# A four-batch decoder layer on one core: third buffers for the fronts, another order of the head, and the last FFN in the decay banks

## The chip, the cores and the metric

The kernel runs on one core of one Trainium2 chip. The metric is the device time of one execution in microseconds. TensorE multiplies and transposes, VectorE, ScalarE and GpSimd work elementwise, SyncE issues the DMAs. PSUM has eight banks of 128 x 512 floats; TensorE writes only there.

## What is computed

Four batches of 256 tokens, 256 features each. A selective-scan mixer, an attention with given context, and a feed-forward network with two LoRA experts a token:

```python
x = x + mamba(layernorm(x))     # 512 channels, 16 states, 4 taps, int8-like quantising
x = x + xattn(ctx, layernorm(x))
x = x + ffn(layernorm(x))       # 704 wide, top 2 of 8 experts, rank 16

# mamba
x, z = split(x @ W_in.T);  x = quant(x)
u = quant(silu(conv(x) + conv_b))
dt_in, B, C = split(u @ W_x.T)
dt = softplus(dt_in @ W_dt.T + dt_bias)
h[t] = exp(dt*A) * h[t-1] + dt*u * B       # for each channel and state
y = (sum_n h*C + D*u) * silu(z);  y = fwht(y) @ W_out.T
```

Everything is float32; products of already quantised values are done in three bfloat16 parts.

## The kernel before

Channels lie on the partitions, four tiles of 128. The scan has 128 steps of 128 x 512 elements: 32 for each batch, a step being one channel tile and two states over 256 tokens. The last batch is cut into two units of 128 tokens (unit 3 and unit 4), 16 steps each with four states; units 0, 1 and 2 are batches 0, 1 and 2. For each step ScalarE makes the decays into PSUM (`decays`, L1019, two banks in turn), GpSimd the input (`scan_input`, L1212, three buffers), VectorE scans (`scan`, L1461), TensorE turns groups of states (`turn_h`, L651, two banks), and VectorE weighs a turned state with C and adds it up (`weigh`, L1472).

Around the scan of batch b lie its *front* (functions `f_...`: norm, input projections `f_proj_x` and `f_proj_z`, clip, quantising, convolution, Silu, `f_u`, `f_xproj`, `f_split`, `f_dtproj`, softplus, `f_dt`, `f_dtu`) and, for each unit, its *rest* (`o_...`: output of the mixer; `a_...`: attention; `n_...`: norm; `g_...`: router; `ffn_...`). An FFN has six tiles f of 128 rows. For each there is a base product (`ffn_base`, L765) and two LoRA halves (`ffn_lora`, L779); ScalarE takes the tanh and a copy (L1100, L1103), VectorE gates (`ffn_gate`, L1610), GpSimd multiplies and sums (`ffn_pair`, L1246 to L1254); then `ffn_ranks` (L790), `ffn_down` (L803), `ffn_down_lora` (L811) and the output sum `e_out` (L1628). Tiles with even f use bank work2, odd f work3, for every unit.

Every engine runs an in-order program. What stands where is set by one clock of *beats*, eight for each scan step: the tables `AT_F0` to `AT_F3` and `AT_R0` to `AT_R4` give every piece of a front or rest its beat, for each engine apart, and the block for an engine goes through the beats and writes what is due. Data order is kept by semaphores: a piece waits until its inputs are there and its buffer is read out. `take(bank, events)` makes TensorE wait for the readers that the bank had last. The head of the program, ahead of the first scan, is batch 0's front, which uses banks of its own (`head`: x in work1 and work2, z in work0 and work3, the convolution in work3 and h_t0), and the preparation of weights (`setup_...`, `split_wx`, `hadamard4`, `hadamard_out`, `rank_turn`).

Buffers that a front fills and a rest reads, `zs` (gate), `u_t` (quantised input) and `c_t` (C), are double: `f_gate`, `f_u` and `f_ccopy` of batch b wait for the rest of batch b - 2.

Of the kernel before, what the change touches and what calls it, by code (L numbers as in the profile page):

```python
# [19 lines left out]
BF16 = mybir.dt.bfloat16  # L20
# [61 lines left out]
    "act.f_ccopy": (491,), "act.f_abs": (489, 490), "act.f_exp": (489, 490), "act.f_softplus": (491,),
    "dve.f_clip": (481, 482), "dve.f_conv": (483, 485), "dve.f_silu": (484, 485), "dve.f_uclip": (484, 485),
    "dve.f_gate": (483, 485), "dve.f_dt": (486, 486), "dve.f_dtu": (486, 486), "pool.f_rstd": (480,),
    "dve.f_stats": (480,), "sp.x_load": (580,), "sp.b_store": (692,),
# [3 lines left out]
    "act.f_split": (640,), "act.f_softplus": (728,), "pe.f_proj_z": (636, 676), "act.f_xcopy": (464, 520),  # L89
    "dve.f_dtu": (741, 756), "pe.f_turn": (428,), "act.f_exp": (704, 720), "act.f_vtanh": (536, 568),  # L90
    "act.f_abs": (704, 720), "pool.f_rstd": (420,), "act.f_tap": (464, 464, 520, 520), "pe.f_proj_x": (444, 460),
    "act.f_xn_copy": (440,), "dve.f_gate": (652, 696), "pe.f_cturn": (748,), "pe.f_conv": (516, 557),
    "act.f_u": (584, 624), "dve.f_stats": (408,), "act.f_q": (464, 520), "sp.x_load": (480,),
    "dve.f_silu": (548, 600), "sp.b_store": (696,), "pe.f_dtproj": (636, 724), "act.f_ztanh": (641, 680),
    "dve.f_clip": (456, 512), "dve.f_dt": (736, 740), "pe.f_xproj": (628, 628), "act.f_norm": (416,),
    "act.f_ccopy": (736,), "dve.f_conv": (528, 576), "dve.f_uclip": (577, 620),
# [3 lines left out]
    "dve.f_stats": (476,), "act.f_tap": (536, 537, 544, 552), "act.f_u": (584, 601), "pe.f_conv": (532, 580),  # L100
    "dve.f_silu": (576, 592), "pe.f_proj_x": (508, 516), "act.f_ccopy": (728,), "dve.f_clip": (520, 528),
    "act.f_exp": (680, 697), "act.f_softplus": (712,), "dve.f_uclip": (577, 596), "pool.f_rstd": (484,),
    "pe.f_turn": (500,), "act.f_abs": (672, 696), "act.f_xn_copy": (512,), "pe.f_proj_z": (588, 660),
    "act.f_norm": (504,), "act.f_vtanh": (560, 592), "sp.b_store": (628,), "pe.f_dtproj": (636, 684),
    "act.f_ztanh": (600, 664), "sp.x_load": (568,), "act.f_xcopy": (528, 537), "dve.f_dtu": (724, 728),
    "pe.f_xproj": (604, 628), "act.f_q": (529, 538), "pe.f_cturn": (724,), "act.f_split": (632,),
    "dve.f_conv": (552, 588), "dve.f_gate": (604, 668), "dve.f_dt": (724, 724),
# [3 lines left out]
    "pool.ffn_pair": (492, 492, 500, 500, 500, 516, 532, 540, 564, 581, 581, 596), "pool.hot_e": (582,),  # L111
    "dve.p_mask": (657,), "pe.ffn_down": (660, 668, 676, 676), "dve.a_mask": (368,), "pe.o_turn": (302, 316),
    "act.a_probs": (376,), "pe.a_scores": (348,), "pool.a_rstd": (364,), "pool.p_sum": (668,),
    "pool.hot_diff": (468,), "pool.n_rstd": (388,), "dve.g_weights": (456,), "dve.g_hcopy": (460,),
    "pe.ffn_base": (404, 428, 494, 500, 548, 564), "pe.g_lora": (452,),
    "pe.ffn_lora": (469, 476, 493, 493, 494, 501, 509, 516, 548, 564, 565, 581), "pool.o_gate": (332, 332),
    "act.ffn_act": (473, 473, 482, 496, 505, 513, 528, 529, 561, 576, 584, 592), "pe.o_proj": (332,),
    "pe.ffn_down_lora": (676,), "dve.a_x2": (376,), "pe.n_turn": (404,), "act.n_norm": (392,), "act.a_qk": (60,),
    "pe.ffn_ranks": (644, 644, 644), "dve.g_hot": (452,), "sp.store": (784,), "dve.e_out": (688,), "pe.a_qk": (53,),
# [1660 lines left out]
```

## Time and profile before

| | |
|---|---|
| time, median of three runs | 416.14 us (415.66 to 417.71) |
| the profiled execution | 416.82 us |
| its span, first to last instruction | 415.0 us |
| mean granted TensorE clock | 0.909 of full speed |
| busy: TensorE, VectorE | 344.2 us (83%), 348.9 us (84%) |
| busy: ScalarE, GpSimd | 253.0 us (61%), 281.9 us (68%) |
| 128 scans, 120 weighings on VectorE | 154.7 us, 87.6 us |
| 128 scan inputs on GpSimd | 162.7 us |

The span is what the trace shows; the time of an execution has a little around it. Busy shares are means over the whole span, and the stages differ.

### The profile page before, as it was taken

Reading aid. Unit: us, or ns where it says so; the run is one execution under the profiler, and the core shown is the slowest. Engines: PE = TensorE matmul, PEld = TensorE weight load, DVE = VectorE, ACT = ScalarE, POOL = GpSimd, SP = SyncE. Lnnn points to the kernel's source line nnn. Section 1 sums busy time; section 2 is a strip of 40 time slices with the busy share of each in tenths; the row PEclk is TensorE's granted clock in tenths of the full one; section 3 lists DMA queues with packets and bytes.
Section 4 is the critical chain, followed back from the end, with each engine's and each line's share of the span. In section 5 each row is a group of like instructions: output and inputs, shape, how many; then the busy total and the mean of one; then the engine's idle time right before and its main releaser. Section 6 shows DMA issues by size and latency. Waiting matters only on the chain. (4 is left out here: it accounts for less than half of the span.)

```text
span 415.0 us, 6681 instructions
## 1 busy us (share of the span) xinstructions
PE 344.2 (83%) x1850; PEld 269.9 (65%) x1850; DVE 348.9 (84%) x584; ACT 253.0 (61%) x650; POOL 281.9 (68%) x360
## 2 busy tenths in 40 slices
PE   6886876386777788799979988788899999999986
PEld 3764644264455576488866766676658787688885
DVE  7944899999999999999999999899979989655221
ACT  3759878656654466788754695776664773205131
POOL 1703676476576475689997664799988899726564
PEclk9997988558689598989999997999989999999999
DMA  7921011111002111010102010110100000000000
GB/s 280 408 103 49 27 51 27 51 53 51 25 0 57 46 28 51 1 25 28 28 25 61 18 37 29 39 50 8 47 28 25 26 2 1 2 0 28 1 14 13
DMA packets 12500, 19.13 MB, mean 46 GB/s; under 512 B 1072, under 2 KB 8688, under 8 KB 12208
## 3 DMA queue, kind: packets, MB, share of 16 engines
q1 hardware_dynamic: 12464, 18.71, 13.8%
q8 instruction: 15, 0.25, 0.2%
q14 instruction: 21, 0.17, 0.1%
HBM read 17.59 MB, written 1.11 MB: 45 GB/s over the span
## 5 line engine op out<-in xcount | busy, mean ns | idle before, releaser
L1212 POOL TENSOR_TENSOR bu<-b_rep,dtu 128x512 f32<-128x512 f32 x128 | 162.7, 1277 | 82.6 <-DVE h L1461 63.5
L1019 ACT ACTIVATE decay<-dt,small 128x255 f32<-128x255 f32 (+1 forms) x320 | 122.6, 424 | 64.5 <-DVE h L1461 64.1
L1461 DVE TENSOR_TENSOR_SCAN h<-decay,bu 128x512 f32<-128x512 f32 x128 | 154.7, 1211 | 1.8 <-issue 0.9
L651 PE MATMUL h_t<-small,h 128*128 128x128 f32 x512 | 83.5, 297 | 36.8 <-DVE acc L1472 33.4
L651 PEld LDWEIGHTS h_t<-small,h 128*128 128x128 f32 x512 | 63.3, 152 | 56.8 <-DVE h L1461 31.5
L1472 DVE SCALAR_TENSOR_TENSOR acc<-h_t,c_t,acc 128x512 f32<-128x512 f32 x120 | 87.6, 730 | 4.6 <-PE h_t L651 4.3
L765 PE MATMUL work<-xf_t,ffn 128*128 128x256 f32 (+1 forms) x240 | 47.0, 340 | 1.2 <-ACT xf_t L1063 0.7
L1246 POOL TENSOR_TENSOR aw<-hg,h 128x256 f32<-128x256 f32 (+1 forms) x60 | 37.9, 637 | 9.8 <-DVE hg L1610 6.3
L765 PEld LDWEIGHTS work<-xf_t,ffn 128*128 128x128 f32 x240 | 37.9, 191 | 5.7 <-ACT xf_t L1063 1.3
L1610 DVE SCALAR_TENSOR_TENSOR hg<-ht,work 128x256 f32<-128x256 f32 (+1 forms) x60 | 21.4, 359 | 21.0 <-ACT h L1103 16.4
L582 PE MATMUL work<-xn_t,w_in 128*128 128x256 f32 x128 | 34.8, 425 | 4.6 <-DVE dt L1442 3.8
L1100 ACT ACTIVATE ht<-work 128x256 f32<-128x256 f32 (+1 forms) x60 | 20.1, 334 | 23.6 <-PE work L779 23.3
L582 PEld LDWEIGHTS work<-xn_t,w_in 128*128 128x128 f32 x128 | 26.6, 215 | 9.7 <-DVE dt L1442 4.3
L779 PE MATMUL work<-xad,ffn 128*128 128x256 f32 (+1 forms) x120 | 27.9, 358 | 4.7 <-DVE hg L1610 2.5
L779 PE MATMUL work<-xa,ffn 128*128 128x256 f32 (+1 forms) x120 | 25.5, 339 | 1.9 <-DVE xa L1593 1.9
L779 PEld LDWEIGHTS work<-xad,ffn 128*128 128x128 f32 x120 | 19.8, 199 | 8.1 <-issue 6.5
L790 PE MATMUL work<-aw,ffn 128*128 128x512 f32 (+1 forms) x60 | 23.6, 532 | 0.0
L803 PE MATMUL work<-ffn,aws 128*128 128x256 f32 x96 | 23.1, 380 | 0.0
L779 PEld LDWEIGHTS work<-xa,ffn 128*128 128x128 f32 x120 | 19.4, 191 | 4.0 <-DVE xa L1593 2.5
L1103 ACT ACTIVATE h<-work 128x256 f32<-128x256 f32 (+1 forms) x60 | 20.1, 335 | 0.9 <-POOL aw L1246 0.8
L601 PE MATMUL work<-q,conv_d 128*128 128x256 bf16 x126 | 18.3, 310 | 2.6 <-DVE dt_abs L1408 1.5
L1252 POOL TENSOR_TENSOR aws<-aw,e_rep 128x256 f32<-128x256 f32 (+1 forms) x30 | 18.6, 618 | 2.4
(161 smaller groups left out, 495.1 us busy)
## 6 DMA issues: line engine op xcount, KB each, us to landing
b_rep<-b_rows SPq DMA_DIRECT2D x32, 256.0 KB, 3.3
ffn<-in_ffn SPq DMA_DIRECT2D x1, 3912.0 KB, 14.0
x_t<-in_x SPq DMA_DIRECT2D x4, 256.0 KB, 3.4
w_in<-in_w_in SPq DMA_DIRECT2D x1, 1024.0 KB, 5.6
x_res<-in_x SPq DMA_DIRECT2D x4, 256.0 KB, 2.9
out<-x SPq DMA_DIRECT2D x3, 256.0 KB, 2.1
...
```

Source lines behind the costliest of these rows:

```text
L582: last = mm(pair(bank, j), w_in[:, k, c * P:c * P + P], xn_t[:, k, :], start=(k == 0), stop=(k == DK - 1))
L651: last = turn(h_t[k % 2][:, c * P:c * P + P], h[:, (4 * g + c) % HRING, m * P:m * P + P], ident[:, :])
L765: mm(pair(bank, o)[:, cols], w[:, k, f * P:f * P + P], xf_t[:, k, cols], start=(k == 0 and o == 0), stop=False, skip_group_check=True)
L779: last = mm(pair(bank, o)[:, cols], lb[:, f * P:f * P + P], (xad if i else xa1)[:, o, cols], start=False, stop=True, skip_group_check=True)
L790: last = mm(pair(ffn_ps[0])[:, :, cols], la2[:, f, :], aw[:, f, :, cols], start=(f == 0), stop=(f == FT - 1))
L803: mm(pair(ffn_ps[1], a), aws[:, f, a * P:a * P + P], w2[:, f, :], start=(i == 0 and f == 0), stop=False, skip_group_check=True)
L1019: last = go(bank[:, j, 1:], dt[b % 2][:, c, cols][:, 1:], ACT.Exp, scale=a_log[:, c, n + j:n + j + 1])
L1212: made = tt(into, blocks_of(b_rep[:, g % BRING, :], blocks), dtu[b % 2][:, c:c + 1, cols].to_broadcast([P, blocks, cols.stop - cols.start] ...
L1246: tt(aw[:, f, i, cols], hg[:, j % 2, cols], h3[:, j % 2, cols], ALU.mult).then_inc(s["h_act"], 1)
L1461: ve.tensor_tensor_scan(h[:, k % HRING, :], decay[k % 2][:, :], bu[:, k % 3, :], 0.0, ALU.mult, ALU.add).then_inc(s["scanned"], 1)
L1472: stt(out=dst, in0=src, scalar=c, in1=dst, op0=ALU.mult, op1=ALU.add).then_inc(s["weighed"], 1)
L1610: stt(out=hg[:, j % 2, cols], in0=ht[:, j % 2, cols], scalar=1.0, in1=pair(ffn_ps[f % 2], 0)[:, cols], op0=ALU.add, op1=ALU.mult).then_inc ...
```

## The change

It has four parts.

1. `zs`, `u_t` and `c_t` become triple, and the three waits go to batch b - 3. `f_dt` and `f_dtu` get an explicit wait for the last reader of the double `dt` and `dtu`.
2. The FFN of unit 4 uses the two decay banks instead of work2 and work3, and its base products wait for the last scan.
3. In batch 0 the positive part of the softplus (`dt_pos`) is computed on VectorE (`f_pos`) instead of ScalarE. `f_split` writes `dt_in` ahead of `bc_t`. `hadamard4` waits for `wx_lo`.
4. All tables of beats are new.

```diff
-        zs = [sb(f"zs{i}", [P, CT, T]) for i in range(2)]
-        u_t = [sb(f"u{i}", [P, CT, T], BF16) for i in range(2)]
+        zs = [sb(f"zs{i}", [P, CT, T]) for i in range(3)]
+        u_t = [sb(f"u{i}", [P, CT, T], BF16) for i in range(3)]
...
+        def ffn_bank(u, i):
+
+            return decay[i] if u == UNITS - 1 else ffn_ps[i]
...
                 pe.wait_ge(s["n_xft"], u + 1)
-                bank, n = ffn_ps[f % 2], 2 * FT * u + 4 * (f // 2) + f % 2 + 1
+                if u == UNITS - 1:
+                    pe.wait_ge(s["scanned"], STEP_ALL)
+                bank, n = ffn_bank(u, f % 2), 2 * FT * u + 4 * (f // 2) + f % 2 + 1
                 take(bank, ("h_copy", n), ("h_gate", n))
...
                 act.wait_ge(s["f_uclip"], 2 * b + i + 1)
-                if b >= 2:
-                    act.wait_ge(s["o_skip"], 2 * (last_unit(b - 2) + 1))
-                go(u_t[b % 2][:, 2 * i:2 * i + 2, :], v[:, 2 * i:2 * i + 2, :], ACT.Identity,
+                if b >= 3:
+                    act.wait_ge(s["o_skip"], 2 * (last_unit(b - 3) + 1))
+                go(u_t[b % 3][:, 2 * i:2 * i + 2, :], v[:, 2 * i:2 * i + 2, :], ACT.Identity,
                    bias=magic[:, 1:2]).then_inc(s["f_u"], 1)
...
-                go(bc_t[:, :], pair(bank, 1)[0:2 * NS, :], ACT.Copy).then_inc(s["f_b"], 1)
                 go(dt_in[:, :], pair(bank, 0), ACT.Copy, scale=QS).then_inc(s["f_dtin"], 1)
+                go(bc_t[:, :], pair(bank, 1)[0:2 * NS, :], ACT.Copy).then_inc(s["f_b"], 1)
...
+            def f_pos(b, i):
+
+                dve.wait_ge(s["f_abs"], 2 * b + i + 1)
+                dve.wait_ge(s["f_u"], 2 * b + 2)
+                for j in range(2):
+                    c = 2 * i + j
+                    last = ts(dt_pos[:, c, :], pair(front_bank(b, "dt", i), j), dt_bias[:, c:c + 1], 0.0, ALU.add,
+                              ALU.max)
+                last.then_inc(s["f_pos"], 1)
...
 AT_F0 = {
-    "pe.f_xproj": (482, 482), "pe.f_cturn": (484,), "pe.f_dtproj": (483, 484), "act.f_norm": (480,),
+    "pe.f_xproj": (482, 482), "pe.f_cturn": (483,), "pe.f_dtproj": (482, 482), "act.f_norm": (480,),
```

TensorE in the head, before the change: batch 0's x projections (work1, work2), a z projection (work0), the convolutions (work3, h_t0), the other z projection (work3), batch 1's transposes, then the first `f_xproj` product.

```order
L582 MATMUL work1<-xn_t,w_in 128x256 x4
L582 MATMUL work2<-xn_t,w_in 128x256 x4
L582 MATMUL work0<-xn_t,w_in 128x256 x4
L601 MATMUL work3<-q,conv_d 128x256 x18
L601 MATMUL h_t0<-q,conv_d 128x256 x18
L582 MATMUL work3<-xn_t,w_in 128x256 x4
L572 MATMUL work0<-small,x_t 128x128 x4
L620 MATMUL h_t1<-u0,w_x3_0 128x256
```

The same place now.

```order
L586 MATMUL work1<-xn_t,w_in 128x256 x4
L586 MATMUL work2<-xn_t,w_in 128x256 x4
L586 MATMUL work0<-xn_t,w_in 128x256 x4
L586 MATMUL work3<-xn_t,w_in 128x256 x4
L605 MATMUL work3<-q,conv_d 128x256 x18
L605 MATMUL h_t0<-q,conv_d 128x256 x18
L576 MATMUL work0<-small,x_t 128x128 x4
L738 MATMUL work0<-small,ffn 128x128
L624 MATMUL h_t1<-u0,w_x3_0 128x256
```

The second z projection has moved ahead of the convolutions, whose first one uses the same bank, and `rank_turn` (work0 from ffn) has come in ahead of `f_xproj`.

TensorE near the end, before: unit 4's third pair of tiles (f = 4 and 5) and what follows it.

```order
L765 MATMUL work2<-xf_t,ffn 128x128 x4
L779 MATMUL work2<-xa1,ffn 128x128 x2
L765 MATMUL work3<-xf_t,ffn 128x128 x4
L779 MATMUL work3<-xa1,ffn 128x128 x2
L779 MATMUL work2<-xad,ffn 128x128 x2
L779 MATMUL work3<-xad,ffn 128x128 x2
L790 MATMUL work2<-aw,ffn 128x2x128 x4
L803 MATMUL work3<-ffn,aws 128x256 x3
```

The same place now.

```order
L771 MATMUL decay0<-xf_t,ffn 128x128 x4
L785 MATMUL decay0<-xa1,ffn 128x128 x2
L771 MATMUL decay1<-xf_t,ffn 128x128 x4
L785 MATMUL decay1<-xa1,ffn 128x128 x2
L785 MATMUL decay0<-xad,ffn 128x128 x2
L796 MATMUL work2<-aw,ffn 128x2x128 x2
L785 MATMUL decay1<-xad,ffn 128x128 x2
L796 MATMUL decay0<-aw,ffn 128x2x128 x4
L809 MATMUL decay1<-ffn,aws 128x256 x3
L796 MATMUL decay0<-aw,ffn 128x2x128 x2
L817 MATMUL work3<-ffn,ht 128x256
```

Unit 4's products go to the decay banks, and two `ffn_ranks` and the last `ffn_down_lora` of unit 3 (work2, work3) stand among them; unit 3 used to be finished before unit 4's first base product.

## Rows read from the trace of the kernel before

**Rows 1.** Busy time by stage; columns in the first line, counts in brackets.

```profile
core 0: us, PE busy (x) PEld busy (x) DVE busy (x) ACT busy (x) POOL busy (x), PEclk, DMA share, GB/s
39.53:75.00 35.47, 26.48 (x144) 19.23 (x143) 32.13 (x37) 29.92 (x65) 23.81 (x19) 0.84 0.11 31
75.00:300.00 225.00, 182.37 (x956) 142.77 (x957) 219.09 (x333) 149.11 (x371) 165.52 (x176) 0.88 0.12 35
300.00:350.20 50.20, 48.31 (x242) 37.59 (x241) 45.29 (x84) 31.51 (x103) 44.62 (x70) 0.97 0.06 17
350.20:372.70 22.50, 21.71 (x108) 15.82 (x107) 14.43 (x40) 4.01 (x13) 12.53 (x22) 1.00 0.00 1
372.70:393.50 20.80, 19.37 (x141) 17.80 (x141) 8.15 (x32) 7.21 (x30) 13.61 (x32) 1.00 0.04 14
393.50:412.40 18.90, 17.19 (x123) 15.58 (x121) 4.37 (x14) 5.35 (x24) 11.13 (x25) 1.00 0.02 8
412.40:415.00 2.60, 0.00 (x0) 0.00 (x0) 0.48 (x1) 0.00 (x0) 0.00 (x0) 0.91 0.15 50
```

**Rows 2.** Timeline of TensorE, head: start, duration, operation, idle before.

```profile
14.18 2.14 PE L601 MATMUL work<-q,conv_d 128*128 128x256 bf16 x18
...
24.01 2.88 PE L620 MATMUL h_t<-u,w_x 128*128 128x256 bf16 x24 [1.66 <-ACT u L952]
26.83 1.99 PE L561 MATMUL work<-aw,had 128*128 128x256 f32 x8
...
30.82 1.89 PE L582 MATMUL work<-xn_t,w_in 128*128 128x256 f32 x8
36.56 6.63 PE L582 MATMUL work<-xn_t,w_in 128*128 128x256 f32 x16 [3.85 <-DVE dt L1442]
```

**Rows 3.** Timeline of ScalarE, head.

```profile
28.86 0.60 ACT L896 ACTIVATE w_oh<-work 128x512 f32<-128x512 f32 x1 [0.27 <-PE work L561]
...
32.39 0.87 ACT L981 ACTIVATE v<-work,small 128x256 f32<-128x256 f32 x2
...
35.18 1.12 ACT L994 ACTIVATE work<-dt_abs 128x512 f32<-128x512 f32 x2
```

**Rows 4.** Timeline of VectorE, head.

```profile
11.86 2.50 DVE L1372 TENSOR_TENSOR h<-h,w_x 128x576 f32<-128x576 f32 x2
...
35.81 1.29 DVE L1442 TENSOR_TENSOR dt<-work,v 128x512 f32<-128x512 f32 x2 [9.70 <-ACT work L994]
...
39.53 1.22 DVE L1461 TENSOR_TENSOR_SCAN h<-decay,bu 128x512 f32<-128x512 f32 x1 [0.63 <-POOL bu L1212]
```

**Rows 5.** Two single microseconds of the head, columns as in rows 1.

```profile
34.00:35.00 1.00, 0.00 (x0) 0.00 (x0) 0.00 (x0) 1.00 (x1) 0.00 (x0) 1.00 0.00 0
...
36.00:37.00 1.00, 0.44 (x1) 0.44 (x2) 1.00 (x2) 0.98 (x2) 0.00 (x0) 0.50 0.00 0
```

**Rows 6.** Timeline of GpSimd, the first scan inputs.

```profile
37.84 6.48 POOL L1212 TENSOR_TENSOR bu<-b_rep,dtu 128x512 f32<-128x512 f32 x5 [18.95 <-DVE dtu L1449]
```

**Rows 7.** Timeline of VectorE, long waits and unit 3's attention.

```profile
308.68 0.75 DVE L1472 SCALAR_TENSOR_TENSOR acc<-h_t,c_t,acc 128x512 f32<-128x512 f32 x1 [2.26 <-PE h_t L651]
...
341.92 0.42 DVE L1610 SCALAR_TENSOR_TENSOR hg<-ht,work 128x256 f32<-128x256 f32 x1 [1.38 <-ACT ht L1100]
...
346.93 0.46 DVE L1506 SCALAR_TENSOR_TENSOR work<-x,a_mv,work 128x256 f32<-128x256 f32 x1
...
347.96 0.42 DVE L1516 SCALAR_TENSOR_TENSOR work<-masked,work 128x256 f32<-128x256 uint8 x1
348.41 0.42 DVE L1517 TENSOR_REDUCE a_mx<-work 128x1 f32<-128x256 f32 x1
```

**Rows 8.** Timeline of TensorE, unit 4's FFN: the two second LoRA halves.

```profile
396.14 0.61 PE L779 MATMUL work<-xad,ffn 128*128 128x128 f32 x4
397.31 0.68 PE L779 MATMUL work<-xad,ffn 128*128 128x128 f32 x4 [0.56 <-ACT h L1103]
```

**Rows 9.** Two ten-microsecond windows of the middle, columns as in rows 1.

```profile
180.00:190.00 10.00, 10.00 (x56) 8.82 (x55) 9.49 (x14) 7.99 (x22) 9.54 (x11) 1.00 0.01 2
...
200.00:210.00 10.00, 10.00 (x67) 8.92 (x66) 10.00 (x17) 7.57 (x19) 9.84 (x11) 1.00 0.12 29
```

More of the change, by code:

```diff
@@ L82 @@
[L82 to L85, printed above, removed]
+    "pe.f_proj_x": (480, 480), "pe.f_turn": (480,), "pe.f_conv": (481, 481), "pe.f_proj_z": (480, 480),
+    "pe.f_xproj": (482, 482), "pe.f_cturn": (483,), "pe.f_dtproj": (482, 482), "act.f_norm": (480,),
@@ new lines @@
+    "act.f_xn_copy": (480,), "act.f_xcopy": (481, 481), "act.f_q": (481, 481), "act.f_tap": (482, 483, 483, 483),
+    "act.f_vtanh": (484, 485), "act.f_ztanh": (481, 482), "act.f_u": (485, 485), "act.f_split": (486,),
+    "act.f_ccopy": (487,), "act.f_abs": (486, 486), "act.f_exp": (486, 486), "act.f_softplus": (487,),
+    "dve.f_clip": (481, 481), "dve.f_conv": (483, 485), "dve.f_silu": (484, 486), "dve.f_uclip": (485, 486),
+    "dve.f_gate": (482, 482), "dve.f_pos": (486, 486), "dve.f_dt": (486, 486), "dve.f_dtu": (486, 486),
@@ L86 @@
+    "pool.f_rstd": (480,), "dve.f_stats": (480,), "sp.x_load": (580,), "sp.b_store": (692,),
 }
 AT_F2 = {
[L89 to L96, printed above, removed]
+    "act.f_split": (648,), "act.f_softplus": (728,), "pe.f_proj_z": (652, 684), "act.f_xcopy": (512, 520),
+    "dve.f_dtu": (737, 737), "pe.f_turn": (484,), "act.f_exp": (704, 720), "act.f_vtanh": (564, 608),
@@ L97 @@
+    "act.f_ccopy": (792,), "dve.f_conv": (552, 569), "dve.f_uclip": (568, 612),
 }
 AT_F3 = {
[L100 to L107, printed above, removed]
+    "dve.f_stats": (432,), "act.f_tap": (552, 552, 585, 585), "act.f_u": (584, 608), "pe.f_conv": (548, 588),
+    "dve.f_silu": (568, 600), "pe.f_proj_x": (492, 572), "act.f_ccopy": (696,), "dve.f_clip": (496, 578),
@@ L108 @@
+    "dve.f_conv": (560, 596), "dve.f_gate": (560, 600), "dve.f_dt": (668, 692),
 }
 AT_R0 = {
[L111 to L119, printed above, removed]
@@ new lines @@
+    "pe.ffn_down_lora": (719,), "dve.a_x2": (384,), "pe.n_turn": (412,), "act.n_norm": (400,), "act.a_qk": (184,),
+    "pe.ffn_ranks": (676, 676, 676), "dve.g_hot": (433,), "sp.store": (784,), "dve.e_out": (728,), "pe.a_qk": (124,),
+    "sp.res_load": (296,), "dve.o_skip": (304, 312), "pe.g_logits": (428,), "act.n_copy": (424,),
+    "act.g_ecopy": (475,), "dve.g_select": (464,), "pe.g_turn_hot": (452,), "pe.g_turn_e": (484,),
+    "act.g_exp": (440,), "dve.o_x1": (336,), "dve.a_stats": (340,), "dve.a_gate": (344,), "dve.n_stats": (388,),
@@ L137 @@
[L137 to L139 removed]
+    "pe.a_qk": (204,), "pe.o_proj": (324,), "pe.g_logits": (404,), "pe.g_lora": (412,), "pe.g_turn_hot": (412,),
+    "pe.g_turn_e": (420,), "pe.ffn_base": (388, 429, 445, 452, 485, 500),
@@ new lines @@
+    "dve.ffn_gate": (428, 441, 444, 456, 460, 465, 481, 496, 500, 509, 516, 524), "dve.g_weights": (516,),
+    "dve.p_mask": (556,), "dve.e_out": (559,), "pool.n_rstd": (356,), "pe.a_scores": (340,), "act.a_qk": (200,),
+    "act.n_norm": (376,), "pe.n_turn": (380,), "dve.g_hcopy": (416,), "pool.hot_e": (436,), "dve.g_hot": (412,),
+    "dve.a_stats": (340,), "dve.a_x2": (356,), "dve.n_stats": (357,), "pool.hot_diff": (420,), "sp.store": (768,),
+    "dve.a_mask": (348,), "dve.a_gate": (344,), "sp.res_load": (348,), "pe.o_turn": (300, 316),
@@ L172 @@
+    "dve.p_mask": (312,), "dve.e_out": (313,),
 }
 AT_F1 = {
[L175 to L179 removed]
@@ L199 @@
+    "dve.p_mask": (636,), "dve.e_out": (681,),
 }
@@ L619, in f_xproj @@
                     for part in w_x3:
-                        last = mm(pair(bank, j)[0:m, :], part[:, k, j * P:j * P + m], u_t[b % 2][:, k, :],
+                        last = mm(pair(bank, j)[0:m, :], part[:, k, j * P:j * P + m], u_t[b % 3][:, k, :],
                                   start=(n == 0), stop=(n == 3 * CT - 1))
```

200 lines of the change are left out of this document (105 added, 95 removed).

## The prediction, made before the changed kernel had run

> **What bounds the kernel now.** I read the windows by stage first. They split the 415.0 us span into a head of 39.53 us, a scan phase up to the end of the last scan at 350.20, and a tail [rows 1]. In the scan phase VectorE sets the pace: it is busy 32.13 of 35.47 us, then 219.09 of 225.00, then 45.29 of 50.20. Those leave 3.3, 5.9 and 4.9 us idle, 14.2 us in all. GpSimd is close behind only at the end of that phase, with 44.62 of 50.20. In the tail TensorE is the bound: 21.71 of 22.50 us, 19.37 of 20.80, 17.19 of 18.90. After it there are 2.60 us for the last output sum and its store. So the change can gain in three ways: an earlier first scan, less VectorE work or idle time ahead of the last scan, and fewer TensorE waits behind it.
>
> The three timelines of the head show how the first scan comes about. TensorE waits 1.66 us for `u` and starts `f_xproj` at 24.01; it then does the Hadamard product (1.99 us) before `f_dtproj` [rows 2]. ScalarE copies that product (0.60 us twice) and does two Relu pairs (0.87 us each) before the logarithm at 35.18 [rows 3]. VectorE's `dt` follows at 35.81, the first scan at 39.53 [rows 4].
>
> **Head.** Removed from ScalarE ahead of the logarithm: two Relu pairs and two Hadamard copies, 2 x 0.87 + 2 x 0.60 = 2.9 us; removed from TensorE ahead of `f_dtproj`: 1.99 us. They overlap in part. I follow the new order from the end of `f_xproj`: `dt_in` 0.4, one `f_dtproj` 1.0, two Abs pairs 1.7, two Exp 1.3, `c_t` 0.24, table load 1.28: 5.9 us, with handovers 6.1. Before, it was 35.18 - 26.83 = 8.35. That is 2.2 us saved. The four `f_pos` operations now on VectorE run beside Exp, where VectorE is idle, and cost nothing; were they late, 0.8 us.
>
> Against that, `f_xproj` starts later. The second `f_proj_z` now stands ahead of the first convolution and shares its bank, work3. Its gate must be read out first, and on VectorE it waits behind both clips and `setup_wx` (2.50 us [rows 4]). The second clip can run at 12.6, `setup_wx` from 14.2 to 16.7, the two gates to 17.95, so the first convolution starts at 18.0 instead of 14.18 [rows 2] and the second at 20.1. The masks (2.49 us), `setup_wx_low` (1.78) and three operations of 0.7 us then lie between the first convolution and the second `f_uclip`. I get `u` complete at 26.8 and `f_xproj` at 26.85, 2.8 us later. `rank_turn` stands in front of it and needs the big weight load, which was issued at 10.32 and takes 14.0 us: 24.3, so it is hidden. Net: +0.6 us for the first scan.
>
> TensorE's wait ahead of `f_xproj` grows from 1.66 us to about 4 (22.8 to 26.85, broken by one small transpose). In this trace TensorE fell silent at 32.7 and the granted clock read 1.00 in the second from 34, but 0.50 (1.2 of 2.4 GHz) in the one from 36, and eight matmuls then took 3.3 us where they take 1.8 [rows 2, 5]. At that level `f_xproj` (2.88) costs 2.9 us more. I give this an even chance and book half, +1.4. The bounds of the head term are +0.6 and +3.5; I take **+2.0**. The Trainium skill, TensorE: Matmul & The Clock Gate, Part 1, says the gate has just two states, half rate when TensorE has been idle and full rate when busy. The trace agrees; by that rule alone the whole 2.9 us would be paid.
>
> **Scan phase.** The third buffers remove waits of `f_u`, `f_gate` and `f_ccopy` on the rest of batch b - 2. The trace names none of these among VectorE's long waits, so by themselves they are worth nothing here; what counts is the order they allow. (a) The rest of unit 3 is put off: its `a_stats`, `a_gate` and `a_mask` now stand behind the last scan. That takes 0.42 + 0.18 + 0.46 + 0.42 + 0.42 + 0.16 = 2.1 us off VectorE ahead of it; one FFN gate more (0.40) stands ahead: **-1.7** [rows 7]. (b) The first scans now follow each other with one front operation between them, and batch 1's gates and Silu come later. Scans alone are paced by GpSimd's inputs, 6.48 us for five [rows 6], 1.3 each, against 1.15 on VectorE. Eight of them lose 1.0 us, and the second clip waits some 0.5. That is 1.5 us idle where the trace has 3.3: **-1.8**; bounds 0 and -3. (c) Elsewhere VectorE's longest waits are 2.26 us for a turned state and 1.38 for a tanh [rows 7]; the new order has waits of the same kinds at other places. GpSimd gets three FFN operations more ahead of the last scan (3 x 0.8) and one `a_rstd` less (0.85), +1.5 us beside a free share of 5.6. I take 0; bounds -4 (half of the 10.8 us idle after 75 gone, less some) and +4. The last scan ends at 350.2 + 2.0 - 1.7 - 1.8 = 348.7.
>
> **Tail.** The tail's TensorE work is the same but for one `ffn_lora` (0.87) that now precedes the last scan. I walked the new order against the durations of the same operations in the trace. Unit 3's router chain ends later: its normalisation waits on GpSimd behind all of unit 2's FFN, 9.9 us of operations after the last scan input. TensorE has 8.5 us of turns, ranks and one down product to do meanwhile, then the second down product, which waits for that same FFN at about +7.9: covered by 0.6 us. Unit 2 is finished 19.4 us after the last scan; the same work took 21.2 before (22.5 less what unit 4 had had). Then come 35.7 us of matmuls.
>
> Units 3 and 4 before: for each pair of FFN tiles 3.58 us of matmuls and a 0.56 us wait of the last `ffn_lora` for ScalarE and VectorE, which with its slow restart makes a period of 4.37, 0.79 lost; five times, one of which is shown [rows 8]. With unit 4 in the decay banks its two later pairs have unit 3's `ffn_ranks` (0.86) between the two `ffn_lora`, its first pair unit 3's `ffn_down`, and unit 3's last pair is mixed with unit 4's router. Four of five waits go, 3.2 us. Some small waits of unit 4's attention chain come instead (0.2, 0.35, 0.5, 0.45, 0.4 by the walk), about as many as at 373 to 377 before. From the last scan to the last matmul: 19.4 + 35.7 + 1.9 = 57.0, with 0.6 for handovers I did not count 57.6, where it was 62.2: **-4.6**. Bounds: -2 (two waits gone) and -6 (the idle 1.7 + 1.4 + 0.8 of the tail and the 0.87, and the rest of the ratio between the counted and the pipelined matmuls). Two output sums now end together and the second stands behind the first: **+0.5**.
>
> **Sum.** 415.0 + 2.0 - 3.5 - 4.1 = 409.4 of span. The profiled execution took 416.82, 1.8 us more than its span, and is 0.7 above the median of 416.14: 409.4 + 1.8 - 0.7 = 410.5. I say **410**.
>
> **Rivals.**
> - Slow head (413.5): the clock falls ahead of `f_xproj`, the first scan comes 3.5 us later, and the early idle time stays. For it: rows 5. Against: the gap is broken by a transpose. 410.5 + 1.5 + 1.8 = 413.8. Chance 0.20.
> - Nothing moves (416): the tail is work-bound and the waits only change places; TensorE is already busy 0.92 or more of each tail window [rows 1]. Then -0.87 in the tail, +0.6 in the head. Chance 0.12.
> - Slower (419): TensorE becomes the bound in the middle. From 180 to 210 it is busy 10.00, 9.58 and 10.00 of 10 (the first and the last in [rows 9]), and the order moves pieces of the later fronts there: one projection is 1.8 us, a convolution 2.1, `f_xproj` 2.9. Turned states then come late and VectorE waits for them, microsecond for microsecond. It decides once more than about 6 us of such work is added to that stretch; with 8.7 us (two projections, a convolution, `f_xproj`), 410.5 + 8.7 = 419. Against: the order shows the same pieces within two or three scan steps of where they stood. Chance 0.08.
> - Larger gain (405.5): half the idle time after 75 us goes too. Chance 0.05.
> - My forecast (407.5 to 412.5): 0.55.
>
> **Range.** 405.5 to 415.5 leaves out most of the slower case and a part of no change. A run of this kernel is told from no change at about 0.5%, 2.1 us: 414.1 and 418.2. Faster: 0.55 + 0.05 + 0.16 of the slow head + 0.04 = 0.80; same 0.12; slower 0.08.
>
> **What would show it.** First scan at 40.1 (clock kept) or 43 (clock lost); a granted clock under 1 in the windows from 25 to 30; the last scan ending 62 us (before 64.8) ahead of the end of the span or less; TensorE waits of 0.56 us in the FFN once, not five times; VectorE idle in the first 35 us of the scan phase near 1.5 us. I am wrong if the last scan ends later than 350, or if TensorE waits more than 1 us for unit 2's second down product or unit 3's `n_turn`.

## The result and the profile after

The changed kernel takes **405.1 us** (median of five, 404.2 to 407.42) against 415.66 us (414.97 to 417.71) of the kernel before on the same chip: ratio 0.9739, interval 0.9702 to 0.9777. Forecast were 410 and 405.5 to 415.5. The direction was right, the gain of 10.6 us was nearly twice the 5.7 forecast, and the time lies 0.4 us below the range. That last distance is inside the scatter (a later round of the same kernel had a median of 405.92); the size of the gain is not: the interval makes it 9.3 to 12.4 us. The ratios here and below leave out executions more than 1.5% above the fastest of the same kernel: four of e2's twelve, one each of e8 and e13, and three of e15's six, whose median with all six is 407.3 us.

The profiled execution, the slowest of the five (407.42 us), has a span of 405.6 us at a mean granted clock of 0.928 (before 415.0 and 0.909). I cut both spans at the same scans: first scan, scan 16, scan 64, scan 96, end of the last scan, end of the span. Windows of the kernel before, columns as in [rows 1]:

```profile
39.53:71.86 32.33, 24.95 (x138) 18.30 (x138) 29.07 (x33) 26.81 (x62) 22.06 (x18) 0.85 0.12 34
71.86:184.97 113.11, 83.02 (x410) 62.60 (x409) 110.42 (x163) 73.10 (x163) 73.46 (x72) 0.77 0.13 36
184.97:267.02 82.05, 72.92 (x406) 58.33 (x405) 79.97 (x126) 56.34 (x139) 61.96 (x63) 0.96 0.11 33
267.02:350.20 83.18, 76.27 (x393) 60.36 (x392) 77.06 (x132) 54.29 (x176) 76.47 (x114) 0.98 0.08 23
```

The same windows of the changed kernel, and its tail:

```profile
43.44:72.03 28.59, 20.66 (x110) 15.44 (x109) 28.46 (x33) 22.14 (x48) 21.43 (x18) 0.76 0.13 38
72.03:183.24 111.21, 81.99 (x440) 63.20 (x438) 110.04 (x162) 78.13 (x177) 73.01 (x70) 0.85 0.12 37
183.24:264.99 81.75, 73.19 (x415) 58.55 (x414) 81.39 (x128) 57.91 (x144) 64.24 (x68) 1.00 0.12 33
264.99:345.83 80.84, 72.86 (x383) 57.97 (x382) 75.13 (x126) 53.23 (x172) 75.59 (x111) 1.00 0.08 24
345.83:405.60 59.77, 56.10 (x366) 48.76 (x364) 28.44 (x92) 17.43 (x68) 36.40 (x79) 1.00 0.03 10
```

The first scan starts 3.9 us later (43.44 against 39.53), and still the last one ends 4.4 us earlier (345.83 against 350.20): the five stages give +3.9, -3.7, -1.9, -0.3, -2.3, and the tail -5.0. VectorE's idle time ahead of the last scan is 7.4 us where it was 14.1; in steps 0 to 16 it fell from 3.3 to 0.1. (Idle is the length of a window less VectorE's busy time.)

The head, TensorE, in answer to [rows 2]:

```profile
10.62 9.16 PE L586 MATMUL work<-xn_t,w_in 128*128 128x256 f32 x32 [0.78 <-ACT xn_t L920]
...
29.16 4.13 PE L624 MATMUL h_t<-u,w_x 128*128 128x256 bf16 x24 [2.17 <-ACT u L958]
33.81 1.97 PE L645 MATMUL work<-dt_in,w_dt 128*128 128x256 f32 x8 [0.52 <-issue]
```

Single stretches of it, columns as in [rows 1]: the granted clock is 0.50 from 8 to between 14 and 15 and again around 30, so that `f_xproj` takes 4.13 us where it took 2.88. Ahead of both, one small GpSimd operation of batch 0's norm took 1.29 us; it took 0.19 in the kernel before.

```profile
8.00:12.00 4.00, 2.46 (x7) 1.89 (x8) 3.25 (x3) 1.93 (x5) 0.00 (x0) 0.50 0.84 317
12.00:16.00 4.00, 4.00 (x14) 3.27 (x13) 0.69 (x1) 0.72 (x1) 0.00 (x0) 0.66 1.12 347
28.00:32.00 4.00, 2.84 (x14) 1.84 (x15) 0.26 (x1) 0.78 (x2) 2.55 (x2) 0.57 0.02 4
```

```profile
6.20 1.29 POOL L1199 TENSOR_TENSOR f_nb<-f_nb,f_rs 128x2 f32<-128x2 f32 x1
```

All of TensorE's waits behind the last scan (us in total, times, longest), before:

```profile
PE work L779 <- ACT h L1103: 2.2, 4, 0.6
PE work L779 <- DVE hg L1610: 0.8, 2, 0.6
PE h_t L651 <- DVE acc L1472: 0.4, 2, 0.2
PE work L716 <- ACT xf_t L1063: 0.2, 1, 0.2
```

and after:

```profile
PE work L785 <- ACT h L1111: 0.6, 1, 0.6
PE work L771 <- DVE hg L1632: 0.5, 2, 0.3
```

The timeline of TensorE, a pair of unit 4's tiles in the decay banks with unit 3's ranks between the two second LoRA halves, in answer to [rows 8]. No wait is left in front of the second half:

```profile
394.55 0.61 PE L785 MATMUL decay<-xa,ffn 128*128 128x128 f32 x4
395.00 0.61 PE L785 MATMUL decay<-xad,ffn 128*128 128x128 f32 x4
395.44 1.03 PE L796 MATMUL work<-aw,ffn 128*128 128x256 f32 x4
396.31 0.61 PE L785 MATMUL decay<-xad,ffn 128*128 128x128 f32 x4
```

### The profile page after: what moved, and what is told of

It reads as the page before. It is cut to its first block and busy times, and to the rows that moved or that the text cites. A ratio compares the mean times of both kernels' runs of the same rounds, so it can differ in the third digit from the quotient of the medians.

```text
span 405.6 us, 6682 instructions
## 1 busy us (share of the span) xinstructions
PE 335.7 (83%) x1850; PEld 266.1 (66%) x1850; DVE 348.0 (86%) x588; ACT 252.0 (62%) x646; POOL 282.1 (70%) x360
## 3 DMA queue, kind: packets, MB, share of 16 engines
q1 hardware_dynamic: 12464, 18.71, 14.1%
## 5 line engine op out<-in xcount | busy, mean ns | idle before, releaser
L771 PE MATMUL work<-xf_t,ffn 128*128 128x256 f32 (+1 forms) x192 | 41.3, 359 | 1.9 <-DVE hg L1632 1.5
L771 PEld LDWEIGHTS work<-xf_t,ffn 128*128 128x128 f32 x192 | 32.0, 190 | 7.7 <-issue 4.6
L1108 ACT ACTIVATE ht<-work 128x256 f32<-128x256 f32 (+1 forms) x48 | 16.8, 350 | 18.4 <-PE work L785 18.1
L785 PE MATMUL work<-xad,ffn 128*128 128x256 f32 (+1 forms) x96 | 22.9, 360 | 3.8 <-DVE hg L1632 3.2
L1632 DVE SCALAR_TENSOR_TENSOR hg<-ht,work 128x256 f32<-128x256 f32 (+1 forms) x48 | 17.8, 376 | 6.3 <-ACT h L1111 5.7
L785 PE MATMUL work<-xa,ffn 128*128 128x256 f32 (+1 forms) x96 | 21.9, 356 | 1.3 <-DVE xa L1615 1.3
L785 PEld LDWEIGHTS work<-xad,ffn 128*128 128x128 f32 x96 | 15.9, 190 | 7.7 <-issue 6.4
L809 PE MATMUL work<-ffn,aws 128*128 128x256 f32 x84 | 20.2, 380 | 0.0
L1263 POOL TENSOR_TENSOR aws<-aws,aw 128x256 f32<-128x256 f32 (+1 forms) x30 | 18.5, 618 | 2.4
L796 PE MATMUL work<-aw,ffn 128*128 128x512 f32 (+1 forms) x48 | 19.6, 542 | 0.0
```

Of the source, the lines that this page charges most:

```text
L771: mm(pair(bank, o)[:, cols], w[:, k, f * P:f * P + P], xf_t[:, k, cols], start=(k == 0 and o == 0), stop=False, skip_group_check=True)
L785: last = mm(pair(bank, o)[:, cols], lb[:, f * P:f * P + P], (xad if i else xa1)[:, o, cols], start=False, stop=True, skip_group_check=True)
L796: last = mm(pair(ffn_bank(u, 0))[:, :, cols], la2[:, f, :], aw[:, f, :, cols], start=(f == 0), stop=(f == FT - 1))
L809: mm(pair(ffn_bank(u, 1), a), aws[:, f, a * P:a * P + P], w2[:, f, :], start=(i == 0 and f == 0), stop=False, skip_group_check=True)
```

## The experiments

Each ratio is to the kernel before, run on the same chip in the same rounds, with its 95% interval.

### The changed kernel again (e1, e15)

No edit, two further profiles.

> The changed kernel once more, nothing edited. In its first profile the first scan stands at 43.44 us, 3.9 later than before, with the granted clock at 0.50 from 8 to 15 us and again around 29 to 31. Theory (part of that is chance: one GpSimd operation of 1.29 us where it took 0.19 before, and a clock fall that follows from the longer gap): the first scan stands between 40.0 and 42.5 in this profile, with the span at about 403.5. Rival (the order itself gives 43.4): first scan at 43.2 to 43.7 again, span 405.6. In both the last scan ends about 302.4 us after the first one starts, and 59.8 us ahead of the end of the span.

> The changed kernel again, beside e14. Theory (chance moves the clock falls, not the work): first scan between 38.5 and 43.5, steps 0 to 16 between 28.6 and 31.3, steps 64 to 96 either 81.8 or up to 86.5, tail 59.8; 0.974 of before. Rival (the first profile of the changed kernel was an odd one): 38.5 and 86.5 as in the second.

Measured: 0.974 (0.9685 to 0.9796) and 0.9696 (0.9637 to 0.9755). e1's first scan stands at 38.49 us and e15's at 39.98, the last one ends at 346.33 and 344.08, the spans are 406.2 and 403.9. So 43.44 was no property of the order, and the theory of e1 was right in kind but too small in size, since 38.49 is below its range; its other statement, 302.4 us from the first scan to the end of the last, failed (307.84). The windows of e1 at steps 64 to 96, and of e15 there:

```profile
178.44:264.98 86.54, 78.95 (x415) 63.13 (x414) 81.68 (x128) 57.88 (x144) 64.34 (x68) 0.92 0.11 32
```

```profile
179.95:262.98 83.03, 74.53 (x415) 59.68 (x414) 81.47 (x128) 57.93 (x144) 64.24 (x68) 0.98 0.11 33
```

The three profiles have the same instructions with 0.4, 1.6 and 4.9 us of idle time at clocks of 1.00, 0.98 and 0.92. In e1 the clock was at 0.50 from 235.5 to 249.2, behind pauses of 1.55 and 0.49 us; in the windows shown TensorE had no pause itself, and VectorE waited for router products:

```profile
236.00:240.00 4.00, 4.00 (x13) 3.07 (x12) 3.70 (x5) 2.08 (x6) 2.49 (x3) 0.50 0.00 0
240.00:244.00 4.00, 4.00 (x18) 3.58 (x17) 1.53 (x6) 0.55 (x3) 0.49 (x1) 0.50 0.22 66
```

```profile
DVE lg L1570 <- PE work L720: 2.7, 1, 2.7
DVE hot_t L1598 <- PE work L747: 1.5, 1, 1.5
```

The head of e1, TensorE, with the clock at 1.00 throughout:

```profile
8.95 7.15 PE L586 MATMUL work<-xn_t,w_in 128*128 128x256 f32 x32 [0.78 <-ACT xn_t L920]
...
25.01 0.33 PE L738 MATMUL work<-small,ffn 128*128 128x128 f32 x1 [2.79 <-DMA ffn<-in_ffn]
25.46 2.88 PE L624 MATMUL h_t<-u,w_x 128*128 128x256 bf16 x24
```

The 4.95 us between the two heads (43.44 and 38.49) can be read off: the projections start 1.67 later in the first profile (behind the long GpSimd operation), take 2.01 longer, and `f_xproj` takes 1.25 longer.

One order gives a head between 38.5 and 43.4 and steps 64 to 96 between 81.8 and 86.5. This chance is worth about as much as the whole gain that I had forecast.

### Third buffers alone, decay banks alone (e2, e3)

One line of each; `u_t` and `c_t` go the same way, and both runs have the explicit waits of `f_dt` and `f_dtu`.

```diff
-        zs = [sb(f"zs{i}", [P, CT, T]) for i in range(2)]
+        zs = [sb(f"zs{i}", [P, CT, T]) for i in range(3)]
```

> The kernel before with the three third buffers alone (waits on batch b - 3, and the two explicit waits of dt and dtu), every table, bank and line of the head as before. Theory (no wait on a double buffer was ever reached; what counts is the order): 415.7 us, within 0.3%, VectorE idle 14 us in the scan phase as before. Rival (the waits on the rest of batch b - 2 were the hidden cause of idle time in the middle): 6 us less, 409.5, with VectorE idle 7 to 8 us.

```diff
+            return decay[i] if u == UNITS - 1 else ffn_ps[i]
```

> The kernel before with unit 4's FFN in the decay banks alone, every table as before. Theory (the five waits of 0.56 us in front of the second LoRA half are waits for ScalarE and VectorE, so only other work between the products removes them): 415.7 us, within 0.3%, the waits still there, 64.8 us from the last scan to the end. Rival (the banks hold the products up): the waits go, 3.2 us, 412.5, 61.6 us from the last scan to the end.

Measured: 1.0033 (0.9994 to 1.0071) and 0.9992 (0.9956 to 1.0027). Neither is worth anything by itself. Both profiles have 64.8 us behind the last scan. (e2's profile is of its fastest execution, 413.36 against a median of 418.38, and its idle time of 10.7 us up to the last scan is not to be read as a gain.) Their steps 0 to 16 keep the old order, and show how far one order's profiles differ there: 3.2 us of idle time in e2, 2.3 in e3, 3.3 in the kernel before.

```profile
39.98:71.26 31.28, 23.87 (x137) 17.81 (x136) 28.96 (x33) 26.70 (x62) 22.15 (x18) 0.87 0.12 35
```

### More wake-up products (e4)

```diff
-WAKE = 13
+WAKE = 20
```

> The changed kernel with 20 blank matmuls at the very start instead of 13, so that TensorE is busy up to about 7.3 us. Theory (the gap of 2.99 us after the 13 blank ones lets the granted clock fall to 0.50 from 8 to 15 us, and the slow x and z projections, 9.16 us for 32, delay all of the head): the clock reads 1.00 from 8 to 15, the 32 projections take about 7.3 us and the first scan comes 1.5 to 2.5 us earlier than in the changed kernel run beside it; 403.0 us against 405.1. Rival (the head waits for VectorE's gates, setup_wx and masks all the same): projections shorter, the first scan within 0.5 us, time within 0.2%. Second rival (the 7 further matmuls delay the first transposes): later by 0.5 us.

Measured: 0.9736 (0.9687 to 0.9785), no different from the changed kernel (0.974). The projections took 7.14 us at full clock, but the fall came at `f_xproj` instead (4.51 us), and the first scan at 40.13.

### Parts of the tables (e5, e6, e16)

e5 is the kernel before with the new `AT_R2` to `AT_R4` and the decay banks. e6 is the changed kernel with the old `AT_R1` to `AT_R4` and without the decay banks. The two are no complements, as e6's text has it: the new `AT_R1` is in neither. e16, the changed kernel with the old `AT_R1`, is the two put together.

> The kernel before with the tail part alone: the tables AT_R2, AT_R3 and AT_R4 of the change and unit 4's FFN in the decay banks, with double buffers and the old head and fronts. Theory (the tail gain stands by itself: unit 4's FFN mixed with the end of unit 3's removes waits between the LoRA halves, and three attention pieces go behind the last scan): 59.8 us from the last scan to the end of the span, where it was 64.8; the last scan ends about 2 us earlier, at 348; first scan unchanged at 39.5 to 40; in all 0.983 of before, some 410 against 417. Rival (the tail gains only because the fronts are out of the way earlier): 62 us or more behind the last scan, 0.99 or above.

> The complement: the changed kernel with AT_R1, AT_R2, AT_R3 and AT_R4 of before and unit 4's FFN in work2 and work3; the new head, triple buffers, AT_F1 to AT_F3 and AT_R0 stay. Theory (the two halves add up): steps 0 to 16 take 28.6 us with 0.1 idle where before took 32.3 with 3.3 idle, and 64.8 us lie behind the last scan as before; 0.990 of before, some 413 against 417. Rival (the whole gain of the first steps is given back in steps 64 to 127, which keep their old rests): 0.998 or above. Second rival (the fronts carry most of the gain): 0.98.

> The changed kernel with the table AT_R1 of before (unit 1's rest), all else as changed. Theory (the moved rests of units 2 to 4 need the room that the new fronts leave, above all AT_F3): tail 59.8, steps 96 to 127 in 81 to 82 us, steps 64 to 96 longer by up to 5 because unit 1's rest stands where it did; 0.975 to 0.99 of before. Rival (they need unit 1's rest out of the way): steps 96 to 127 above 90 us as in the run with the tail part alone, and 1.00 or more.

Measured: 1.0337 (1.0302 to 1.0372), 1.0161 (1.012 to 1.0202) and 1.0348 (1.0296 to 1.0401). None of the theories foresaw that each part alone is slower than the kernel before; only the rivals leave room for it (0.99, 0.998 and 1.00 or more). The tails came as promised, 59.8 us in e5 and e16 and 64.9 in e6. So did steps 0 to 16 of e16 (28.6 us); those of e6 took 30.2 with 1.8 idle, with a clock fall from 39.5 to 43.0. The loss is in the steps between. Windows of e5, e6 and e16, steps 64 to 96 and 96 to 127:

```profile
185.87:271.37 85.50, 73.12 (x406) 58.23 (x405) 79.42 (x126) 56.51 (x139) 62.01 (x63) 0.96 0.11 32
271.37:369.71 98.34, 82.52 (x394) 63.67 (x393) 76.99 (x126) 53.71 (x173) 77.47 (x114) 0.91 0.07 20
```

```profile
184.08:275.73 91.65, 77.61 (x404) 61.19 (x403) 81.28 (x127) 56.66 (x140) 63.53 (x66) 0.91 0.10 30
275.73:358.36 82.63, 75.09 (x397) 60.18 (x396) 77.67 (x132) 54.51 (x178) 76.24 (x114) 1.00 0.08 23
```

```profile
180.03:271.19 91.16, 75.87 (x403) 59.83 (x402) 81.40 (x128) 56.72 (x140) 63.62 (x66) 0.93 0.10 30
271.19:369.27 98.08, 82.91 (x396) 64.30 (x395) 76.52 (x126) 54.02 (x175) 76.49 (x112) 0.91 0.07 20
```

VectorE's work in a stage differs by less than 3 us; its idle time is 21.4 and 21.6 us in the last stage of e5 and e16 (6.1 before, 5.7 after), and 10.4 and 9.8 in steps 64 to 96 of e6 and e16 (2.1 before, 0.4 after). e16 differs from the changed kernel in `AT_R1` alone, and lies 9.4 us above it in one stage and 17.2 in the next. The 9.4 go with new fronts and the old rest of unit 1 (e6 has them too, e5 does not), the 17.2 with the new rests of units 2 to 4 and the old one of unit 1 (e5 has them too, e6 does not). So its rival was right: the new fronts and the tail tables both need unit 1's rest at its new place. It is not TensorE's work that bounds those stages: TensorE is busy 82.91 of 98.08 us in the longest, and VectorE waits for TensorE, ScalarE and GpSimd in turn. A piece in the wrong place holds its whole engine up, as here on ScalarE in e16, in front of FFN and decay operations (VectorE stands still for 3.88 us behind it):

```profile
312.15 0.83 ACT L1045 ACTIVATE qk<-work,att 64x256 f32<-64x256 f32 x2 [5.80 <-PE work L666]
312.88 0.37 ACT L1108 ACTIVATE ht<-work 128x256 f32<-128x256 f32 x1
```

Which of the moved pieces is the decisive one I did not separate, and the new `AT_R1` alone in the kernel before was not run.

### GpSimd beside VectorE in the head (e7, e10)

e7 takes a line out of the changed kernel, e10 puts it into the kernel before:

```diff
                 pool.wait_ge(s["ld_out"], 16)
-                pool.wait_ge(s["wx_lo"], 1)
                 tmp = yd
```

> The changed kernel without the one new wait of hadamard4 on wx_lo, so that GpSimd does its four passes over the output weights as soon as these are loaded, from about 11 us, and beside VectorE's setup_wx. Theory (in the kernel before, setup_wx took 2.50 us and setup_wx_low 1.78 for two operations each because GpSimd worked beside them; in the changed one they take 0.86 and 0.88 because it does not): setup_wx takes 2.0 to 2.6 us again, u is complete and f_xproj starts 1 to 2 us later than in the changed kernel, and the first scan with it. Time 0.2 to 0.4% above the changed kernel, which runs from run to run may hide; the profile decides. Rival (they got faster by their new place or layout): both stay below 0.9 us.

> The kernel before with one line of the change: hadamard4 waits for wx_lo. Theory (VectorE's setup_wx and setup_wx_low, 2.50 and 1.78 us for two operations each, are stretched by GpSimd's passes beside them): they take 0.86 and 0.88, the second clip, the second convolution and u come 1 to 1.6 us earlier, and the first scan at 38 to 39 instead of 39.5. Rival (masks or hadamard_out pay for it, since GpSimd's passes now fall beside the masks and the product waits for them): the masks take above 4 us instead of 2.49 and the first scan stays at 39.5 or comes later.

Measured: 0.9851 (0.9806 to 0.9895), against 0.974 of the changed kernel; and 1.008 (1.005 to 1.011). e7 cost more than the 0.2 to 0.4% forecast, and its theory failed in the place: `hadamard4` came at 18.15, behind GpSimd's norm of batch 1, so it did not meet `setup_wx` (0.86 us still) but met the masks. `f_xproj` started at 30.37, 3.4 us later than in e15, and the first scan at 44.89:

```profile
16.05 0.86 DVE L1380 TENSOR_TENSOR h<-h,w_x 128x576 f32<-128x576 f32 x2
...
19.26 5.80 DVE L1394 TENSOR_TENSOR masked<-aws 128x512 uint8<-128x512 uint8 x4
```

5.80 us for four operations that take 2.49 without GpSimd beside them. In e10 the two `setup_wx` pieces do fall to 0.88 and 0.89:

```profile
11.93 0.88 DVE L1373 TENSOR_TENSOR h<-h,w_x 128x576 f32<-128x576 f32 x2
```

but the first scan comes at 44.47. Neither text had the reason: in that order GpSimd's norm of batch 1 stands behind `hadamard4`, ScalarE waits for it, and the tanh of batch 0's second convolution is queued behind that wait, so that VectorE is held 4.44 us:

```profile
22.31 1.09 ACT L902 ACTIVATE x_t<-x_t,f_nb,f_rs 128x256 f32<-128x256 f32 x2 [3.52 <-POOL f_nb L1191]
```

```profile
24.53 0.69 DVE L1430 SCALAR_TENSOR_TENSOR v<-h_t,v 128x512 f32<-128x512 f32 x1 [4.44 <-ACT h_t L945]
```

### The positive part back on ScalarE (e12)

The line in `f_abs`; VectorE's `f_pos` is no longer issued.

```diff
-                for j in range(2) if b else ():
+                for j in range(2):
```

> The changed kernel with batch 0's positive part back on ScalarE: two operations of 0.87 us in each of the two f_abs pieces, all else as changed. Theory (they stand in front of the logarithm again): the logarithm starts 1.7 us later after the end of f_xproj, some 7.9 us instead of 6.1, and the first scan comes 1.7 us later if the clock does the same as in the changed kernel. Rival (VectorE's or TensorE's part was later anyway): no change in that distance.

Measured: 0.9789 (0.9749 to 0.983). From the end of `f_xproj` to the logarithm e12 needs 37.96 - 30.84 = 7.1 us, the changed kernel 39.09 - 33.29 = 5.8: 1.3 us for the move, where 1.7 were expected. TensorE's gap in front of the first scan grows with it from 2.53 to 3.85 us, and in this profile the clock fell there (38.0 to 44.8); steps 0 to 16 had 2.8 us of idle time. The first scan stands at 42.31, but `f_xproj` was slow in this profile too (5.39 us).

### Holding the clock with blank products (e8, e9, e11, e13, e14)

```diff
                 take(f_ps, ("rank_col", 1))
+                fill(f_ps, 9)
                 pe.wait_ge(s["ld_ffn"], 16)
...
                 bank = front_bank(b, "z", i)
+                if b == 1 and i == 0:
+                    fill(h_t[1], 11)
```

`fill` issues blank matmuls; the first one has the `take` line, which shows as context, moved ahead of the wait. The first edit is in e8, e11 and e14 (e8 has also seven in `n_turn` of unit 1), the second in e14, and with 16 and in the kernel before in e13. e11 has 20 wake-up products at the start, e14 has 18. In e9 (16, kernel before) and e11 (11) the products stood ahead of `f_proj_x` of batch 1 instead.

> The changed kernel with blank matmuls of 128x128 by 128x512 in two TensorE gaps: 9 ahead of rank_turn (the gap of 2.8 us in front of f_xproj) and 7 ahead of the turns of unit 1's normalised input (a gap of 1.6 us near 233 us, in which the granted clock had fallen from 235.8 to 250 in one of the three profiles of this order and in the one with 20 wake-up products). Theory (a clock fall is what makes steps 64 to 96 take 86.5 us with 4.9 idle instead of 81.8 with 0.4, and another one makes f_xproj take 4.1 to 4.5 us instead of 2.9): with the gaps filled both stay at 1.00: first scan at 38.5 to 39, steps 64 to 96 in 82 us, span 401 to 402. Rival (the fall comes from something else than these gaps): 86.5 again and 405 to 406. Second rival (the blank products delay turned states): steps 64 to 96 above 83 with the clock at 1.00.

> The kernel before with 16 blank matmuls (3.4 us) in TensorE's gap of 3.85 us between batch 1's two x projections, ahead of the first scan. Theory (a part of the idle time of steps 0 to 16 comes from the granted clock of 0.50 between 36 and 42.5, which stretches batch 1's projection and convolution): the clock stays at 1.00 there, steps 0 to 16 take 30.3 to 31 us with 1.5 to 2 idle where before had 32.3 with 3.3. Rival (it is the order of VectorE alone): 32.3 and 3.3 again with the clock at 1.00.

> The changed kernel with 20 wake-up products, 9 blank ones ahead of rank_turn and 11 in the gap of 2.53 us between batch 1's two x projections. Theory (the clock falls of the head and of the first steps follow these gaps): 1.00 in every microsecond up to 45, first scan at 38.5 to 39.6 in place of up to 43.4, steps 0 to 16 in 28.6 us. The time still hangs on whether the clock falls between 232 and 250: 401 to 406. Rival (the fall only moves to the next gap): steps 0 to 16 or 16 to 32 longer by 1.5 us, as with the first fillers.

> The kernel before with 16 blank matmuls ahead of the wait of batch 1's first z projection, that is inside the gap of 3.85 us in front of the first scan. Theory (clock and order each hold a part of the early idle time: with a fall there the changed order showed 1.8 and 2.8 us of it, without one 0.1): the clock stays at 1.00 between 36 and 43, and steps 0 to 16 take 30.5 to 31 us with 1.5 to 2 idle where before took 32.3 with 3.3. Rival (order alone): 3.0 or more idle at full clock. Second rival (clock alone): below 0.5.

> The changed kernel with 18 wake-up products, 9 blank ones ahead of rank_turn and 11 in the gap of 2.53 us in front of batch 1's first z projection. Theory (every clock fall up to 45 us follows a gap that is now filled): first scan at 38.5 to 39.2, steps 0 to 16 in 28.6 us, 1.00 in every microsecond up to 50; about 2 us below the changed kernel beside it on average, 0.995 of it, since that one has a fall in two of three profiles. Rival (the fall comes a little later instead, among the first turns): steps 0 to 32 longer than 61.5 us, no gain.

Measured: e8 0.9754 (0.9707 to 0.9801), e9 1.0065 (1.0033 to 1.0097), e11 0.9825 (0.9776 to 0.9874), e13 0.999 (0.996 to 1.002), e14 0.9724 (0.9685 to 0.9763).

e9 and e11 were misplaced: behind the wait, so that they pushed batch 1's projection back. That makes them a measurement of something else. The windows of steps 0 to 16 of e9, e13 and e14:

```profile
40.77:76.60 35.83, 28.19 (x153) 19.13 (x154) 29.08 (x34) 26.81 (x62) 22.05 (x18) 0.86 0.10 30
```

```profile
39.83:71.21 31.38, 22.96 (x136) 17.01 (x135) 28.96 (x33) 26.70 (x62) 22.16 (x18) 0.89 0.12 35
```

```profile
39.23:67.82 28.59, 19.47 (x110) 14.40 (x109) 28.46 (x34) 22.15 (x48) 21.44 (x18) 0.82 0.12 38
```

In e9 the 16 products are 3.4 us of TensorE at full clock, and these steps take 3.5 us more (6.8 idle where before had 3.3): VectorE's early idle time is batch 1's projection and convolution being late. In e13 the gap is filled, the clock reads 1.00 from 36 to 44, and 2.4 of the 3.3 us remain. What went is VectorE's wait of 0.8 us for batch 1's projection. So in this pair the clock held 0.9 us and the order the rest; my theory of halves gave the clock too much, its rival was nearer. But 0.9 us is also how far single profiles of the old order differ: e3 has 2.3 us idle with a fall half as long (38.1 to 41.5) and no blank products, e2 has 3.2. The order's part does not rest on e13 alone: every profile with the new order and no fall in the last microseconds ahead of the first scan has 0.1 us (the changed kernel three times, e4, e7, e14, e16), while a fall there brought 1.8 in e6 and e8 and 2.8 in e12. In e14 the head and the first steps went as forecast (first scan 39.23, no fall before 46), but e15 beside it had the same stages from scan 0 on, and the intervals of the two overlap: blank products gain nothing that I can show. In e8 and e11 `f_xproj` ran at full clock (2.89 and 2.88 us), but the clock fell near 37 instead, and steps 0 to 16 had 1.8 and 4.2 us of idle time. In e8 the gap at `n_turn` was filled, yet the clock fell ahead of it, at 232, and steps 64 to 96 took 82.3 us.

## Why the forecast was off

**The step that failed** is (b) of the scan phase, "That is 1.5 us idle where the trace has 3.3: -1.8; bounds 0 and -3." Measured: -3.7 in all three profiles of the changed kernel, 0.1 us idle and 0.6 us less work, and still -2.7 against e3, the quickest profile of the old order in these steps. The mechanism was right (fewer front operations between the first scans), its size was not. I had let GpSimd's inputs pace the scans at 1.3 us each and had the second clip wait 0.5 us. VectorE after, in e15:

```profile
42.50 0.69 DVE L1417 TENSOR_SCALAR dt_abs<-work 128x512 f32<-128x512 f32 x1
43.10 6.97 DVE L1483 TENSOR_TENSOR_SCAN h<-decay,bu 128x512 f32<-128x512 f32 x6
```

and GpSimd beside it:

```profile
38.30 15.09 POOL L1221 TENSOR_TENSOR bu<-b_rep,dtu 128x512 f32<-128x512 f32 x12 [9.90 <-DVE dtu L1471]
```

An input takes 1.26 us and a scan 1.16, so inputs lose 0.1 us a scan. But the clip stands in between and lets them run ahead: worked out from these rows, the third input is ready at 42.1 and its scan starts at 43.1, the eighth at 48.4 with its scan at 48.9. The clip fills the loss; I had added the two. (The figures of the forecast, 1.3 against 1.15, also make 1.2 us for eight scans and not 1.0.) My bound of -3 was the idle time alone and left out the operations that move behind scan 16.

**Head, +2.0 booked.** Measured +3.9, -1.0 and +0.4 in the three profiles, +1.1 on average. The order at full clock (e1) gives -1.0 where I had counted +0.6. I priced `setup_wx` and `setup_wx_low` at 2.50 us ([rows 4]) and 1.78 (below), which GpSimd's passes beside them had stretched; without these they take 0.86 and 0.88, and `f_xproj` started in e1 at 25.46, not 26.85. Two things keep `hadamard4` away from them, and I had priced neither: it stands behind GpSimd's norm of batch 1 (which is enough for `setup_wx`, as e7 shows), and it waits on `wx_lo` (which spares the masks; without it e7 has 3.3 us of stretching there). What the stretching is, the Trainium skill, SBUF — State Buffer, section SBUF: two separate sides, says: the shared port pair is an exclusive lock between a GpSimd operation that reads SBUF and a VectorE operation with two SBUF inputs, held for the whole instruction. The traces agree (2.50 against 0.86, 5.80 against 2.49). What clock and chance add on top was 4.95 us in the first profile, 0 in e1 and 1.5 in e15. I had the clock fall only ahead of `f_xproj`, where it cost 1.25 of the 2.9 us in the first profile and nothing in the other two; it also fell in the x projections (9.16 and 8.61 us against 7.15 for 32), and 1.67 us were lost before these began. `setup_wx_low` in the kernel before:

```profile
15.82 1.78 DVE L1380 TENSOR_TENSOR w_x<-h,w_x 128x576 bf16<-128x576 f32 x2
```

**(a), -1.7:** steps 96 to 127 took 2.3, 1.8 and 2.1 us less. Right. **(c), 0 between -4 and +4:** steps 16 to 96 took 2.2 less, 2.8 more and 0.8 less. Right, but I had taken these bounds for the order; in the three profiles, which have one order, it is the clock that moves the stage.

**Tail, -4.1 with the output sums:** -5.0 in all three profiles. The waits of 0.56 us went from five to one, as forecast, and the last matmul ends 57.1 us after the last scan (402.37 + 0.59 - 345.83), where I had counted 57.0 and added 0.6 for handovers that did not come. The 0.5 us for a second output sum did not come either: 2.7 us lie behind the last matmul, as before. These two make 1.1 us; the rest of the count was 0.2 us too low.

The three profiles sum to -9.4, -8.8 and -11.1 us, -9.8 on average against the -5.6 of the sum: 1.9 us in (b), 0.9 in the head, 0.9 in the tail, 0.4 in (a), 0.1 in (c). All of it is against one profile of the kernel before. The misses in the head and in (c) are averages of three profiles that lie up to 5 us apart, so that (c) came out at 0 is luck; those in (b) and the tail came three times alike.

**The rivals.** The slow head came about in the first profile, 3.9 us later where it was priced at 3.5, but by luck: the fall ahead of `f_xproj`, its mechanism, was the smallest of three causes. Its sum also left the early idle time in place, and that went all the same. "Nothing moves" was wrong in the tail and in the first steps; steps 64 to 96 hardly moved in the first profile (-0.3). TensorE as the bound in the middle did not occur. The order of pieces there did prove delicate: with one table of ten left as it was (e16) the kernel is 3.5% slower than before, by waits and not by TensorE's work. The larger gain had half the idle time after 75 us going as its mechanism; it fell from 10.9 (behind scan 16) to 7.2 us in the first profile and 8.7 in e15, and rose to 12.2 in e1, so the time was reached by another way.
